# Moved small products, score splits, row tiles and late mixing, and stores issued from GpSimd's queue

### What is the reference?

```python
h = gelu(cond @ W0 + b0); h = gelu(h @ W1 + b1)
att = softmax(h @ W2 + b2)                                  # 32 x 8
agg_w = einsum('bk,koi->boi', att, weight)                  # 32 x 128 x 128
y = einsum('boi,bih->boh', agg_w, x) + (att @ bias_k)[:, :, None]   # x: 32 x 128 x 2048
dots = softmax(y @ centroids.T / 0.1)                       # 64 clusters
hits = dots > 0.01
query_sel = any(hits, axis=1)          # over the second axis
cluster_sel = any(hits, axis=0)
row_sel = cluster_sel[assignments]
dense = y @ weight_ffn.T + bias_ffn                         # 4096 rows, 2048 x 2048
out = x + where(query_sel[:, None] & row_sel[None, :], dense, 0)
```

### What was edited?

Positions are moved, and the stores change their queue. The first small product (`h1`) and the wait for its inputs move from the start of TensorE's program to position 2 (the second product to position 4), the split of the centroid dots (`DT_AT`) from 2 to 1 position after the last dots of a pair. The first 16 row tiles are loaded from position 44 on at 2.5 positions' distance, not from 20 on at 4, and each is summed 8 positions after its load, not 5. The mixing of the last unit of a phase comes three positions later. For the next to last unit of all, the mixing comes at 7 and not 9 positions after its end, and its finish is woven into the final unit's code, which on VectorE is laid out in another order. All stores of partial sums and of `out` are issued from GpSimd's queue.

```diff
+for n in SECOND:
+    if n % UNITS == UNITS - 1:
+        MIX_AT[END[n] + 12] = MIX_AT.pop(END[n] + 9)
+        FINISH_AT[END[n] + 13] = FINISH_AT.pop(END[n] + 10)
...
-FIN_STORE_AT = after(10, 14)
-MIX_AT[END[LAST - 1] + 9] = MIX_AT.pop(END[LAST - 1] + 5)
+FIN_STORE_AT = after(10, 16)
+MIX_AT[END[LAST - 1] + 7] = MIX_AT.pop(END[LAST - 1] + 5)
+del FINISH_AT[END[LAST - 1] + 6]
...
-ROWS_LOAD_AT = {20 + 4 * i if i < 16 else 138 + 3 * (i - 16): i for i in range(ROWS)}
-ROWS_SUM_AT = {at + 5: i for at, i in ROWS_LOAD_AT.items()}
+ROWS_LOAD_AT = {44 + 5 * i // 2 if i < 16 else 138 + 3 * (i - 16): i for i in range(ROWS)}
+ROWS_SUM_AT = {at + 8: i for at, i in ROWS_LOAD_AT.items()}
...
-DT_AT = {at + 2: pair for pair, at in enumerate(SCORED)}
+DT_AT = {at + 1: pair for pair, at in enumerate(SCORED)}
...
 # SyncE: store_partials, store_fin, the final stores and the final waits leave its program
-                if at in STORE_AT:
-                    store_partials(STORE_AT[at])
-                if at in FIN_STORE_AT and FIN_STORE_AT[at] // UNITS in BLOCK:
-                    store_fin(place(FIN_STORE_AT[at]))
...
 # GpSimd, behind its memsets, selects and iotas
+            for at in range(LENGTH + 16):
+                if at in STORE_AT:
+                    store_partials(STORE_AT[at])
+                if at in FIN_STORE_AT and FIN_STORE_AT[at] // UNITS in BLOCK:
+                    store_fin(place(FIN_STORE_AT[at]))
...
+                nc.gpsimd.dma_start(out[batch_of(FINAL), :, a + c * BANK:a + (c + 1) * BANK],
+                             fin[:, slot, BANKS[c]]).then_inc(fin_out[slot], 16)
...
 # VectorE, behind the stream; the halves are the steps of the old loop, one function each
             make_offset(FINAL)
+            combine_half(0)
+            add_dense(FINAL - 1)
+            split_half(0)
+            mask_dense(FINAL - 1)
+            add_residual(FINAL - 1)
+            add_half(0)
+            combine_half(1)
+            mask_half(0)
+            split_half(1)
+            residual_half(0)
+            add_half(1)
+            mask_half(1)
+            residual_half(1)
...
 # TensorE
-            pe.wait_ge(small_in_done, 16)
             for at in range(LENGTH):
...
-                if at == 0:
+                if at == 2:
+                    pe.wait_ge(small_in_done, 16)
                     nc.tensor.matmul(h1_ps, w0_sb, cond_sb, start=True, stop=True).then_inc(h1_made, 1)
-                if at == 3:
+                if at == 4:
                     pe.wait_ge(h1_ready, 1)
```

More of the change, by code:

```diff
@@ L551, in load_partials @@
                     sp.dma_start(c_buf[:, slot, :], partial[of][n % UNITS, :, :]).then_inc(c_in[slot], 16)
[L553 to L562, removed]
             def load_agg(f):
@@ L581, in load_fin @@
                 sp.dma_start(fin[:, slot, :], x[batch_of(f), :, a:e]).then_inc(fin_in[slot], 16)
[L583 to L587, removed]
             def load_bias(a, e):
@@ L615, in _ @@
             load_x(4)
-            for at in range(LENGTH + 16):
+            for at in range(LENGTH):
                 if at in X_LOAD_AT:
                     load_x(X_LOAD_AT[at] + 5)
-                if at in STORE_AT:
-                    store_partials(STORE_AT[at])
                 if at in W_LOAD_AT:
@@ L653, in _, with store_partials, store_fin @@
                     load_rowsum(HALF, H)
-                if at in FIN_STORE_AT and FIN_STORE_AT[at] // UNITS in BLOCK:
-                    store_fin(place(FIN_STORE_AT[at]))
[L656 to L664, removed]
         @block.gpsimd
         def _(pool):
+            def store_partials(n):
+                for i, (how, of, to) in enumerate(USES[n // UNITS]):
+                    if to is None:
+                        continue
+                    slot, loads, stores, before = PLAN[n, i]
+                    if how == "keep":
+                        pool.wait_ge(kept, n + 1)
+                    else:
+                        pool.wait_ge(sum_ready, stored(n, i))
+                    nc.gpsimd.dma_start(partial[to][n % UNITS, :, :], c_buf[:, slot, :]).then_inc(c_out[slot], 16)
+            def store_fin(f):
+                slot = f % FIN_RING
+                a, e = columns_of(f)
+                pool.wait_ge(fin_ready, f + 1)
+                nc.gpsimd.dma_start(out[batch_of(f), :, a:e], fin[:, slot, :]).then_inc(fin_out[slot], 16)
             nc.gpsimd.memset(ones[:, :], 1.0).then_inc(ones_ready, 1)
@@ L684, in _ @@
                                allow_small_or_imprecise_dtypes=True).then_inc(cluster_id_ready, 1)
+            for at in range(LENGTH + 16):
[3 more added lines that the diff above has]
+                    store_fin(place(FIN_STORE_AT[at]))
+            a, e = columns_of(FINAL)
+            slot = FINAL % FIN_RING
+            for c in range(2):
+                pool.wait_ge(fin_ready, FINAL + 1 + c)
+                nc.gpsimd.dma_start(out[batch_of(FINAL), :, a + c * BANK:a + (c + 1) * BANK],
+                             fin[:, slot, BANKS[c]]).then_inc(fin_out[slot], 16)
+            for slot in range(FIN_RING):
+                stores = len(range(slot, FINAL + 1, FIN_RING)) + (slot == FINAL % FIN_RING)
+                pool.wait_ge(fin_out[slot], 16 * stores)
         @block.scalar
@@ L776, in _ @@
                     split_w(*W_SPLIT_AT[at])
-                if at == 2:
+                if at == 3:
                     act.wait_ge(h1_made, 1)
@@ L780, in _ @@
                     nc.scalar.activation(h1[:, :], h1_ps, ACT.Gelu, bias=b0_sb).then_inc(h1_ready, 1)
-                if at == 4:
+                if at == 5:
                     act.wait_ge(h2_made, 1)
@@ L897, in make_offset, with add_dense @@
                                                in1=rb[:, 1, :], op0=ALU.mult, op1=ALU.add).then_inc(offset_ready, 1)
[L899 to L902, removed]
+            def add_dense(f):
                 dve.wait_ge(offset_ready, f + 1)
@@ L906, in finish, with mask_dense @@
                                         ALU.add).then_inc(dense_drained, 1)
+            def mask_dense(f):
+                b = batch_of(f)
+                a, e = columns_of(f)
                 dve.wait_ge(dense_drained, f + 1)
@@ L911, in finish, with add_residual @@
                                                op1=ALU.mult).then_inc(masked_ready, 1)
+            def add_residual(f):
+                slot = f % FIN_RING
                 dve.wait_ge(masked_ready, f + 1)
@@ L914, in finish, with combine_half, split_half, add_half @@
                 nc.vector.tensor_tensor(fin[:, slot, :], fin[:, slot, :], temp[:, f % 2, :],
+                                        ALU.add).then_inc(fin_ready, 1)
+            def combine_half(c):
+                slot, loads, stores, before = PLAN[LAST, 0]
+                dve.wait_ge(half_made, c + 1)
+                dve.wait_ge(c_in[slot], 16 * loads)
+                nc.vector.tensor_tensor(c_buf[:, slot, BANKS[c]], c_buf[:, slot, BANKS[c]], z_of(LAST)[:, c, :],
+                                        ALU.add).then_inc(block_ready, 1)
+            def split_half(c):
+                dve.wait_ge(z_hi_ready, FINAL + 1 + c)
+                nc.vector.tensor_tensor(z_lo[:, BANKS[c]], c_buf[:, FINAL_SLOT, BANKS[c]], z_hi[:, BANKS[c]].bitcast(F32),
+                                        ALU.subtract).then_inc(z_lo_ready, 1)
+            def add_half(c):
+                t = temp[:, FINAL % 2, BANKS[c]]
+                dve.wait_ge(offset_ready, FINAL + 1)
+                dve.wait_ge(dense_made, FINAL + 1 + c)
+                nc.vector.tensor_tensor(t, t, e_ps[:, c, :], ALU.add).then_inc(dense_drained, 1)
+            def mask_half(c):
+                b = batch_of(FINAL)
+                a, _ = columns_of(FINAL)
+                t = temp[:, FINAL % 2, BANKS[c]]
+                dve.wait_ge(dense_drained, FINAL + 1 + c)
+                nc.vector.scalar_tensor_tensor(out=t, in0=t, scalar=query_sel[:, b:b + 1],
+                                               in1=row_mask[:, a + c * BANK:a + (c + 1) * BANK], op0=ALU.mult,
+                                               op1=ALU.mult).then_inc(masked_ready, 1)
+            def residual_half(c):
+                slot = FINAL % FIN_RING
+                dve.wait_ge(masked_ready, FINAL + 1 + c)
+                dve.wait_ge(fin_in[slot], landed(FINAL, FIN_RING))
+                nc.vector.tensor_tensor(fin[:, slot, BANKS[c]], fin[:, slot, BANKS[c]], temp[:, FINAL % 2, BANKS[c]],
                                         ALU.add).then_inc(fin_ready, 1)
@@ L1014, in _ @@
                 if at in FINISH_AT and FINISH_AT[at] // UNITS in BLOCK:
-                    finish(place(FINISH_AT[at]))
+                    f = place(FINISH_AT[at])
+                    add_dense(f)
+                    mask_dense(f)
+                    add_residual(f)
                 if at == 5:
```

### What did one profiled run look like?

One profiled execution on the slowest core, in us unless ns is written; L12 is line 12 of the kernel. 1 busy time (PEld: TensorE's weight loads), 2 busy tenths in 40 slices (PEclk: granted clock), 3 DMA queues, 4 the chain that ended last, 5 costly groups with the idle time before them and its releaser, 6 DMA issues.

```text
span 1481.4 us, 16739 instructions
## 1 busy us (share of the span) xinstructions
PE 1411.7 (95%) x6420; PEld 1166.8 (79%) x6420; DVE 1091.1 (74%) x1148; ACT 394.5 (27%) x500; POOL 1.6 (0%) x12
## 2 busy tenths in 40 slices
PE   6969999999999999999999998999999999899997
PEld 4757888788888788887888887888878888788885
DVE  5676667766675787988978887445588888887775
ACT  5344434445333211222211121011121121211110
POOL 0000000000000000000000000000000000000000
PEclk9989999999999999999999999999999999999998
DMA  7545553556444887988878988899897786866642
GB/s 274 194 165 187 190 195 125 195 205 220 173 160 145 316 285 266 342 302 326 308 268 318 358 319 311 315 327 344 271 354 251 258 305 209 319 236 226 223 140 93
DMA packets 112593, 370.92 MB, mean 250 GB/s; under 512 B 12529, under 2 KB 24961, under 8 KB 112513
## 3 DMA queue, kind: packets, MB, share of 16 engines
q1 hardware_dynamic: 112512, 369.84, 69.2%
HBM read 281.70 MB, written 88.09 MB: 250 GB/s over the span
## 4 chain that ended last, share of the span: by engine, by line
PE 78%; DVE 10%; DMA 5%; issue 4%; ACT 2%; SPq 1%; DVEq 0%; ACTq 0%
PE z_ps L1212 68%; PE e_ps L1176 6%; PE e_ps L1135 4%; DMA w_raw<-in_w 3%; DVE x_lo L850 2%; DVE w_raw L857 1%; ACT x_hi L698 1%; DMA w_raw<-in_w_rows 1%; DVE dx_lo L924 1%; DVE w_lo L862 1%; DVE c_buf L874 1%; DMA packed<-in_small 1%; ACT w_hi L712 1%; DVE temp L909 1%; DVE agg_w L981 0%
## 5 line engine op out<-in xcount | busy, mean ns | idle before, releaser
L1212 PE MATMUL z_ps<-w_hi,x_hi 128*128 128x512 f32 x1792 | 562.4, 394 | 16.1 <-DMA packed<-in_small 14.8
L1212 PE MATMUL z_ps<-w_lo,x_hi 128*128 128x512 f32 x1792 | 557.5, 392 | 0.0
L1212 PE MATMUL z_ps<-w_hi,x_lo 128*128 128x512 f32 x1792 | 556.2, 391 | 0.0
L1212 PEld LDWEIGHTS z_ps<-w_hi,x_hi 128*128 128x128 f32 x1792 | 331.6, 190 | 81.3 <-DMA packed<-in_small 14.8
L1212 PEld LDWEIGHTS z_ps<-w_lo,x_hi 128*128 128x128 f32 x1792 | 338.8, 189 | 72.1
L1212 PEld LDWEIGHTS z_ps<-w_hi,x_lo 128*128 128x128 f32 x1792 | 338.4, 189 | 71.5
L698 ACT CAST x_hi<-x_raw 128x1024 fp32r<-128x1024 f32 x80 | 84.2, 1052 | 594.1 <-PE z_ps L1212 569.7
L874 DVE TENSOR_TENSOR c_buf<-c_buf,z_ps 128x1024 f32<-128x1024 f32 x95 | 114.4, 1218 | 93.4 <-PE z_ps L1212 90.7
L905 DVE TENSOR_TENSOR temp<-temp,e_ps 128x1024 f32<-128x1024 f32 x63 | 76.8, 1219 | 77.6 <-PE e_ps L1176 77.2
L1176 PE MATMUL e_ps<-z_hi,agg 128*128 128x512 f32 x256 | 94.5, 410 | 19.1 <-DVE z_lo L883 13.0
L850 DVE TENSOR_TENSOR x_lo<-c_buf,x_hi 128x1024 fp32r<-128x1024 f32 x31 | 38.0, 1225 | 93.5 <-ACT x_hi L698 93.5
(11 more groups left out here) (104 smaller groups left out, 842.6 us busy)
## 6 DMA issues: line engine op xcount, KB each, us to landing
x_raw<-in_xT SPq DMA_DIRECT2D x190, 512.0 KB, 6.6
w_raw<-in_w SPq DMA_DIRECT2D x96, 512.0 KB, 5.6
c_buf<-partial_m SPq DMA_DIRECT2D x64, 512.0 KB, 6.2
fin<-in_x SPq DMA_DIRECT2D x64, 512.0 KB, 5.4
out<-fin SPq DMA_DIRECT2D x63, 512.0 KB, 3.5
partial_m<-c_buf SPq DMA_DIRECT2D x32, 512.0 KB, 2.9
w_raw<-in_w_rows SPq DMA_DIRECT2D x32, 512.0 KB, 5.2
partial_n<-c_buf SPq DMA_DIRECT2D x32, 512.0 KB, 4.2
```

Of the source, the lines that this page charges most:

```text
L1212: last = nc.tensor.matmul(z_of(n)[:, c, :], xt[:, s, kt * P:(kt + 1) * P], wt[:, j % W_RING, c * BANK:(c + 1) * BANK], start=(kt == 0 and ...
```

### How long did it take before?

| what | value |
| --- | --- |
| time, median of 3 runs | 1490.57 us (1485.64 to 1491.29) |
| the profiled execution's own time | 1483.14 us |
| its span | 1481.4 us |
| mean granted TensorE clock | 0.987 of full speed |
| TensorE matmul busy | 1411.7 us (95%) |
| VectorE busy | 1091.1 us (74%) |
| ScalarE busy | 394.5 us (27%) |
| GpSimd busy | 1.6 us |
| stores of `out`, 512 KB, issue to landing | 3.5 us median, from SyncE's queue |
| stores of partials, 512 KB | 2.9 and 4.2 us median, from SyncE's queue |
| SyncE's queue waiting for VectorE's `fin` before a store of `out` | 279.0 us in 38 waits |

### What did the forecast say?

TensorE was taken to set the time, busy 1411.7 of 1481.4 us, the rest nearly all its own waits. Terms 20 + 2 + 3 + 10 + 4 = 39 us, 34 kept, gave 1456 us, range 1444 to 1476.

### Faster or slower?

Faster: a run takes 3.7% less time than it did.

The changed kernel takes 1433.3 us (median of 4 runs, 1429.54 to 1434.77), the kernel before 1488.44 us (median of 4). The ratio is 0.9626, 95% interval 0.9596 to 0.9655: faster by 3.7%, 55 us. The profiled executions have spans of 1432.2 and 1481.4 us, 49.2 us apart; what follows accounts for these 49.2 us.

The account below looks back on a forecast made before the run.

Parts of the forecast that it names:

- 20 us here and 2 us of clock: Waits for the split of the dots: moving it one position earlier, with later row tiles, takes back 20 us, clock 2 us.
- the 27.9 us of waits: TensorE's waits for the split of the dots in the kernel before, its largest waits; 20 us were to be taken back.
- Holding back 5 us: Of the 39 us sum only 34 were kept, as some waits would come back later behind the busy VectorE.
- The start: TensorE waits until 14.8 us for small inputs; 3 of 4.6 us counted, as later weight tiles pace the first unit.
- The phase ends: Of 13.0 us of mixing waits, nearly all at phase ends, 10 us go by mixing three positions later.
- The end: Final combine no longer behind the previous unit's finish: two waits of 6.1 us shrink by 5 us, 4 net of stores.
- the 1 us for GpSimd's queue: At the kernel's end, stores issued from GpSimd may cost 1 us of the 5 us gained there.
- The row tiles: Three more positions to land, with a SyncE queue without store waits, take away the long stall; within the 20 us.
- the long stall: Split behind ScalarE row sums waiting for a late tile: TensorE worked 2.2 of 10 us, clock fell to 0.81.
- The part of the queue: SyncE's queue, no longer waiting for stores, helps the later row tiles take away the long stall; within the 20 us.
- The way to the slower side: GpSimd stores land late, c_buf and fin come free late, fifth-phase units wait 2 us or more: 1500 us; slower 0.04.

### Why was the prediction wrong?

The main cause of the measured 55 us is the split of the centroid dots one position earlier on VectorE. Put back alone it costs 22.8 us (1456.09 against 1433.3 us), put into the kernel before alone it brings 23.1 us (1463.72 us, where the kernel before took 1486.83). Put back on both engines it brings back 17.4 us of TensorE's waits, and put back on VectorE alone, with ScalarE left as changed, 17.6 us of waits and a time of 1451.77 us. The low part of the split frees the PSUM bank that the next pair's dots wait for, and it no longer stands behind an x split of 1.22 us.

The direction was right, and so was the list of TensorE's waits. The size was too small: 34 us were forecast, 55 us measured, and 1433.3 us lies below the range of 1444 to 1476 us.

- **The step that failed** was the term "20 us here and 2 us of clock" for the waits behind the score split. Between the first and the last dots the change brought 36.9 us: idle time fell from 29.1 to 0.5 us, and the same matmuls took 8.3 us less. Two things were mis-sized. 8 us of the 27.9 us of waits were left in the forecast, and none stayed. And the clock was counted as 2 us from one long stall alone: in this stretch of the kernel before TensorE was busy for 11.0 us at a clock of 0.50, which cost 5.5 us, and the rest of the 8.3 us goes with the number of stops. With the split put back, 17.4 us of waits came with 8.7 us more busy time, 6.6 us of it by the clock, though no wait was longer than 3.6 us. The loss should have been read as the busy time of the stretch against that of an equal stretch without stalls.
- **Holding back 5 us** of the sum, for waits that come back behind a busy VectorE, was half right: the waits for `w_lo` and `x_lo` at phase changes grew from 1.3 to 6.5 us. But the sum that it was taken from was already too low.
- **The start**, where 3 us were to come back once the small inputs are no longer waited for: right. The first product begins at 8.5 and not at 14.8 us, and the first dots come 3.0 us sooner; the later weight tiles take the rest, as forecast.
- **The phase ends**, where mixing three positions later was to bring 10 us: the waits fell by 9.3 us. With the mixing put back alone the kernel took 1439.67 us, so this part is worth 6.4 us, as weight and x waits at the phase changes give some back.
- **The end**, 5 us for the final unit's new order less 1 us for the stores: the waits in the final unit fell by 3.9 us, from 6.1 to 2.2. From the end of the last VectorE instruction to the end of the span it takes 3.8 us and not 2.7, and 2.7 us again with all stores issued from SyncE, so the 1 us for GpSimd's queue was right.
- **The row tiles**, of which the forecast said that with SyncE's free queue they would take away the long stall: the tiles put back alone gave 1441.28 us, 8.0 us more, with 6.6 us of waits before 110 us. The part of the queue was wrong: with all stores issued from SyncE again no wait for the split came back, and the kernel took 1437.92 us, whose interval overlaps that of the changed kernel. Between 44 and 110 us, where the late tiles stood, SyncE's queue of the kernel before had waited 60.7 us for VectorE to free x buffers and 3.9 us for a store's data. With the early tiles the queue can have mattered little: 8.0 us of these waits stood with stores from SyncE (the earlier split alone in the kernel before) and 6.6 us with stores from GpSimd (the tiles put back), two kernels that differ in other parts too.
- **The way to the slower side**, stores that land later and hold buffers: a store of `out` landed after 4.9 us and not 3.5 us and one of `partial_n` after 6.8 and not 4.2 us (medians), but no 2 us per unit followed. Only a part of this is GpSimd's queue: with the same kernel's stores from SyncE the two took 3.8 and 6.0 us. What TensorE waited for in the phases with stores was a few us at phase changes.

By medians, leaving one part out costs 22.8 us (split), 8.0 us (row tiles), 6.4 us (phase ends) and 4.6 us (stores, not settled). The start and the end were not tried alone; the remainder of 13 us is put down to them and to what the parts share, which is not shown.

### What carries over to other kernels?

In a program order shared by several engines, an instruction that frees a buffer for the critical engine should stand ahead of long work that is needed later; one position in a table was worth 1.6% here, although the engine it was moved on was 74% busy and never the bottleneck. When stalls are to be priced, take with them the slower matmuls behind: compare the busy time of the same matmuls in a stretch with stalls and in one without, and read the granted clock beside it. And where a long stall has two causes in a row (a late tile, then a late split), removing either takes only a part, so each should be undone alone before it is credited.

### What did the runs show of the hardware?

What waits cost beyond their own length is seen in the stretch from the first to the last matmul of the centroid dots, the same 1993 or 1994 matmuls in each kernel (us). The clock's part is half of the busy time at 0.50, and a stop is a stretch in which no matmul runs:

| kernel | idle | busy | more than changed | busy at 0.50 | the clock's part | stops |
| --- | --- | --- | --- | --- | --- | --- |
| changed | 0.5 | 385.7 | 0 | 0 | 0 | 1 |
| row tiles put back | 7.0 | 389.9 | 4.1 | 8.4 | 4.2 | 3 |
| earlier split alone in the kernel before | 10.7 | 389.4 | 3.7 | 5.6 | 2.8 | 6 |
| split put back | 17.4 | 394.4 | 8.7 | 13.1 | 6.6 | 14 |
| split put back on VectorE only | 18.0 | 390.2 | 4.5 | 3.4 | 1.7 | 15 |
| kernel before | 29.1 | 394.0 | 8.3 | 11.0 | 5.5 | 16 |

What the clock leaves of the added busy time is nothing with 3 stops, 0.9 us with 6 and 2.1 to 2.8 us with 14 to 16, so it goes with the number of stops; why is not shown. The clock's part does not follow from the sum of the waits. The split put back on both engines and on VectorE only gave the same 14 waits, and the clock fell behind four of them in one trace and behind one in the other. A wait of 2.0 us was enough in two of these places, while behind others of up to 2.3 us in the other trace the clock stayed at 1.00. What decides between them is not shown.

GpSimd's issue of a 512 KB store took a steady time beside a VectorE that was 76% busy (duration ns min, median, max, first and last start us; changed kernel):

```profile
L654 POOL DMA_DIRECT2D partial_k<-c_buf x32: 531/531/548, 666.3 to 1030.2; - x32
```

The Trainium skill, "SBUF — State Buffer", section "SBUF: two separate sides", warns that GpSimd cannot write a DMA's descriptors while VectorE runs an instruction in a two-port mode, as that locks it out of the port pair that they share. No sign of it is in the durations of these 32 issues; which of VectorE's instructions would take that pair was not tried here. The Trainium skill, "DMA: Bandwidth & Descriptors", section "Specifications", gives a first-byte latency of about 1 us for GpSimd's path and about 0.6 us for SyncE's. The runs agree in direction for `out`: with only the queue changed its stores landed 1.1 us later from GpSimd's (median 4.9 against 3.8 us), and the end of the kernel came 1.1 us later behind the last VectorE instruction, both more than the page's difference. The stores of partials do not show it: 2.9, 6.8 and 5.9 us from GpSimd's queue, 3.0, 6.0 and 6.4 us from SyncE's.
